# Two RWKV layers in float32: mixing and decay products as pairs of 64-row matmuls, ten small tanh, and new orders of work

## What was changed

- The inner side is laid out in two halves of 64 partitions. Each half of `lor` has the 32 rows of a part and 32 rows of ones; `lor` now has a block of 224 columns for each of the five parts.
- A mixing product is four matmuls with 64 rows instead of four with 128. Two after each other use the upper and the lower 64 rows and write to different PSUM banks.
- The table `w2` holds output chunks 0 and 1 in its upper half, 2 and 3 in its lower half.
- The first product of the decay makes its 64 results twice, on 128 partitions, so that its second product can also be done as pairs of 64-row matmuls. Its tanh covers 128 partitions.
- The tanh of the low-rank parts, one instruction on 96x448, is ten on 32x224.
- The lists of all engines are in new orders, the opening and the end too.

The core of the diff:

```diff
-        lor = sb("lor", P, 2 * N)
+        lor = sb("lor", P, MIX * N)
...
-        tdt = v_x[0:DD, 0:N]
+        tdt = v_x[:, 0:N]
...
@@ lora_mm
-                for m in range(2):
+                for m, ranks in ((0, P), (1, DM)):
                     for c in range(CH):
-                        mm = nc.tensor.matmul(ps_m[0:ROWS, 0, m * N:(m + 1) * N], w1[:, c, m * ROWS:(m + 1) * ROWS], cols(xx, c),
+                        mm = nc.tensor.matmul(ps_m[0:ranks, 0, m * N:(m + 1) * N], w1[:, c, m * P:m * P + ranks], cols(xx, c),
                                               start=(c == 0), stop=(c == CH - 1))
@@ mix_mm
-                for m in range(CH):
-                    mm = nc.tensor.matmul(chunk(ps_m, m), w2[:, j, m * P:(m + 1) * P],
-                                          lor[:, (j // 3) * N:(j // 3 + 1) * N], start=True, stop=True)
+                for m in range(2):
+                    for g in range(2):
+                        rows = slice(g * ROWT, (g + 1) * ROWT)
+                        mm = nc.tensor.matmul(chunk(ps_m, 2 * g + m), w2[rows, j, m * P:(m + 1) * P],
+                                              lor[rows, j * N:(j + 1) * N], start=True, stop=True)
@@ decay_mm
-                    mm = nc.tensor.matmul(ps_x[0:DD, 0, 0:N], td1[:, c, :], cols(xm[0], c), start=(c == 0), stop=(c == CH - 1))
+                    mm = nc.tensor.matmul(ps_x[:, 0, 0:N], td1[:, c, :], cols(xm[0], c), start=(c == 0), stop=(c == CH - 1))
                 mm.then_inc(td_done, 1)
                 for h in range(2):
                     hold_x(h, exp_done, nth(2, s, h + 1))
-                    for m in range(2 * h, 2 * h + 2):
-                        mm = nc.tensor.matmul(chunk(ps_x, m), td2[0:DD, m * P:(m + 1) * P], tdt, start=True, stop=True)
-                    mm.then_inc(w_done, 1)
+                for m in range(2):
+                    for h in range(2):
+                        rows = slice(h * DD, (h + 1) * DD)
+                        mm = nc.tensor.matmul(chunk(ps_x, 2 * h + m), td2[rows, m * P:(m + 1) * P], tdt[rows, :], start=True, stop=True)
+                        if m:
+                            mm.then_inc(w_done, 1)
@@ the list of TensorE, slot
-                do(c_turn_mm, s - 2)
-                do(bonus_mm, s - 1)
-                do(sum_mm, s - 1, 5)
+                do(sum_mm, s - 1, 6)
                 do(mix_mm, s + 1, 1)
-                do(sum_mm, s - 1, 6)
                 do(decay_mm, s + 1)
+                do(mix_mm, s + 1, 2)
                 do(sum_mm, s - 1, 7)
-                do(mix_mm, s + 1, 2)
...
                 do(gate_mm, s + 1)
                 do(lora_mm, s + 2)
                 do(sum_mm, s, 4)
+                do(bonus_mm, s)
+                do(sum_mm, s, 5)
                 do(mix_mm, s + 2, 0)
+                do(c_turn_mm, s - 1)
@@ ScalarE
-                act_on(lor[0:ROWS, :], ps_m[0:ROWS, 0, 0:2 * N], ACT.Tanh).then_inc(lora_act, 1)
+                for j in ORDER:
+                    row = j * DM % P
+                    for g in range(2):
+                        ins = act_on(lor[g * ROWT:g * ROWT + DM, j * N:(j + 1) * N],
+                                     ps_m[row:row + DM, 0, (j // 4) * N:(j // 4 + 1) * N], ACT.Tanh)
+                ins.then_inc(lora_act, 1)
...
-                act_on(tdt, ps_x[0:DD, 0, 0:N], ACT.Tanh).then_inc(td_act, 1)
+                act_on(tdt, ps_x[:, 0, 0:N], ACT.Tanh).then_inc(td_act, 1)
```

More of the change, by code:

```diff
@@ L42 @@
 DM, DD, MIX = 32, 64, 5
-ROWS = 3 * DM
+ROWT = 2 * DM
 ORDER = (1, 0, 2, 3, 4)
@@ L131, in rwkv_kernel @@
         usel = u_flat[:, :].rearrange("p (q n m) -> p q n m", q=CH, n=BTH)
[L132 to L135, removed]
+        LW1, LW2 = 0, CH * MIX * DM
+        LTD1 = LW2 + MIX * E // 2
+        LTD2 = LTD1 + CH * P
+        lora = sb("lora", P, LTD2 + E // 2)
         w1 = lora[:, LW1:LW2].rearrange("p (c n) -> p c n", c=CH)
@@ L425, in opening @@
                 do(load_x, 0)
-                do(load_wa, 0, 1)
+                do(load_s0, 0)
+                do(load_pa, 0)
                 do(load_con, 0)
-                do(load_pa, 0)
+                do(load_wc, 0, 0)
                 do(load_att, 0)
-                do(load_wc, 0, 1)
                 do(load_lora, 0)
-                do(load_pc, 0)
-                do(load_wa, 0, 3)
+                do(load_pg, 0)
                 do(load_x, 1)
@@ L436, in opening @@
                 do(load_wa, 0, 0)
-                do(load_wc, 0, 3)
+                do(load_wa, 0, 3)
                 do(load_att, 1)
-                do(load_s0, 0)
+                do(load_wc, 0, 2)
+                do(load_wa, 0, 1)
                 do(load_v, 0, 0)
-                do(load_wc, 0, 2)
+                do(load_x, 2)
                 do(load_v, 0, 1)
-                do(load_x, 2)
                 do(load_v, 0, 2)
                 do(load_v, 0, 3)
+                do(load_u, 0)
@@ L446, in opening @@
                 do(load_v, 0, 4)
                 do(load_v, 0, 5)
-                do(load_wc, 0, 0)
-                do(load_u, 0)
-                do(load_pg, 0)
+                do(load_att, 2)
+                do(load_wc, 0, 3)
+                do(load_pc, 0)
+                do(load_wc, 0, 1)
             def slot(s):
-                do(weights, s - 2, 7)
-                do(weights, s - 2, 9)
                 do(load_v, s - 1, 6)
+                do(load_v_bh, s - 1)
                 do(load_v, s - 1, 7)
+                do(weights, s - 1, 3)
@@ L458, in slot @@
+                do(load_v, s - 1, 8)
                 do(load_gate, s - 2)
-                do(weights, s - 1, 3)
-                do(load_v_bh, s - 1)
-                do(load_v, s - 1, 8)
-                do(weights, s - 2, 14)
[L463 to L466, removed]
-                do(load_s0, s)
-                do(store_o, s - 2)
-                do(load_v, s - 1, 11)
-                do(load_o, s - 2)
@@ L485, in slot @@
-                do(weights, s - 1, 8)
-                do(load_v, s, 3)
+                do(load_v, s - 1, 9)
+                do(store_o, s - 2)
+                do(load_v, s - 1, 10)
+                do(load_o, s - 2)
+                do(weights, s - 1, 5)
+                do(load_v, s - 1, 11)
+                do(weights, s - 1, 6)
+                do(store_x, s - 3)
+                do(load_v, s - 1, 12)
+                do(weights, s - 2, 14)
+                do(load_residual, s - 2)
+                do(load_v, s - 1, 13)
@@ new lines, in slot @@
+                do(load_v, s - 1, 14)
+                do(load_x, s + 2)
+                do(load_v, s - 1, 15)
+                do(weights, s - 1, 12)
+                do(load_att, s + 2)
+                do(weights, s - 1, 7)
+                do(load_v, s, 0)
+                do(load_ffn, s - 2)
+                do(load_s0, s)
+                do(weights, s - 1, 8)
+                do(load_v, s, 1)
+                do(load_v, s, 2)
+                do(weights, s - 1, 9)
+                do(load_v, s, 3)
@@ L490, in closing @@
             def closing():
-                do(load_v_bh, 13)
                 do(load_gate, 12)
+                do(load_ffn, 12)
+                do(weights, 13, 12)
                 do(load_v, 13, 6)
-                do(load_s0, 14)
-                do(weights, 12, 7)
+                do(weights, 14, 10)
                 do(load_v, 13, 7)
                 do(load_v, 13, 8)
+                do(load_v_bh, 13)
+                do(weights, 13, 8)
                 do(store_o, 12)
-                do(load_ffn, 12)
+                do(load_v, 13, 9)
                 do(load_o, 12)
-                do(weights, 12, 9)
-                do(load_att, 15)
-                do(load_v, 13, 9)
                 do(load_v, 13, 10)
                 do(load_v, 13, 11)
+                do(load_v, 13, 12)
                 do(store_x, 11)
-                do(load_v, 13, 12)
+                do(load_s0, 14)
+                do(load_residual, 12)
                 do(load_v, 13, 13)
                 do(load_v, 13, 14)
-                do(load_residual, 12)
                 do(load_v, 13, 15)
@@ L514, in closing @@
                 do(load_v, 14, 1)
-                do(weights, 14, 7)
                 do(load_v, 14, 2)
-                do(weights, 13, 3)
                 do(load_v, 14, 3)
+                do(weights, 14, 12)
                 do(load_v, 14, 4)
@@ L521, in closing @@
                 do(load_v, 14, 6)
+                do(weights, 13, 6)
+                do(weights, 14, 7)
+                do(weights, 13, 5)
                 do(load_v, 14, 7)
-                do(weights, 14, 9)
                 do(load_v, 14, 8)
-                do(weights, 13, 5)
                 do(load_v, 14, 9)
+                do(load_v, 14, 10)
+                do(load_s0, 15)
+                do(store_o, 13)
+                do(weights, 13, 7)
+                do(weights, 14, 3)
+                do(load_gate, 13)
                 do(load_v_bh, 14)
```

(174 more changed lines are left out.)

180 lines of the change are left out of this document (78 added, 102 removed).

## The program it belongs to

```python
xa = _ln(x, ln1_w, ln1_b)
sx = previous token of xa - xa
xxx = jnp.tanh((xa + sx * maa_x) @ maa_w1).reshape(b, l, 5, DM)     # DM = 32
xxx = jnp.einsum('blfd,fde->blfe', xxx, maa_w2)
xm = xa[:, :, None] + sx[:, :, None] * (maa_stack + xxx)
xk, xw, xv, xr, xg = (xm[:, :, j] for j in range(5))
w = jnp.exp(-jnp.exp(time_decay + jnp.tanh(xw @ td_w1) @ td_w2))    # inner width DD = 64
r, k, v = xr @ Wr.T, xk @ Wk.T, xv @ Wv.T
g = jax.nn.silu(xg @ Wg.T)
# a step of the scan over tokens:
a = k_t[..., :, None] * v_t[..., None, :]
out = jnp.einsum('bhi,bhij->bhj', r_t, u * a + s)
s = a + w_t[..., :, None] * s
# then a norm by head, times g, @ Wo.T, residual, second norm, and a gated product pair (Wfk, Wfr, Wfv)
```

## Baseline

| | |
|---|---|
| time, median of 3 runs | 1354.4 us (1354.01 to 1356.4) |
| the profiled execution: time, span | 1358.01 us, 1356.2 us |
| granted TensorE clock, mean | 0.981 |
| TensorE matmul busy | 1251.4 us, 92%, 7360 instructions |
| TensorE weight load busy | 921.9 us, 68% |
| VectorE busy | 1150.5 us, 85% |
| ScalarE busy | 674.4 us, 50% |
| GpSimd busy | 847.9 us, 63% |

### One profiled run, no edit

One profiled execution on the slowest core, in us unless ns is written; L12 is line 12 of the kernel. 1 busy time (PEld: TensorE's weight loads), 2 busy tenths in 40 slices (PEclk: granted clock), 3 DMA queues, 4 the chain that ended last, 5 costly groups with the idle time before them and its releaser, 6 DMA issues.

```text
span 1356.2 us, 20444 instructions
## 1 busy us (share of the span) xinstructions
PE 1251.4 (92%) x7360; PEld 921.9 (68%) x7360; DVE 1150.5 (85%) x1187; ACT 674.4 (50%) x1362; POOL 847.9 (63%) x644
## 2 busy tenths in 40 slices
PE   4999899999999999999999999999999999987766
PEld 3887677686767678676776867677686766764424
DVE  2499998998989899998989989898998999999710
ACT  3434354644555464455546446554644646453543
POOL 1488587585848757684874858487485847666401
PEclk9999999999999999999999999999999999998888
DMA  7475655555646555874656647455654636656210
GB/s 281 135 219 159 175 158 158 163 155 136 177 122 161 154 163 164 248 228 137 170 152 191 190 127 231 140 161 155 161 155 126 175 106 167 178 140 174 82 54 14
DMA packets 256660, 215.06 MB, mean 159 GB/s; under 512 B 107184, under 2 KB 240432, under 8 KB 254256
## 3 DMA queue, kind: packets, MB, share of 16 engines
q1 hardware_dynamic: 204336, 191.75, 49.6%
q10 hardware_dynamic: 52224, 22.02, 5.9%
HBM read 176.99 MB, written 36.70 MB: 158 GB/s over the span
## 4 chain that ended last, share of the span: by engine, by line
PE 51%; DVE 30%; ACT 9%; issue 6%; DMA 2%; POOL 1%; SPq 1%; ACTq 0%; DVEq 0%
PE ps_x L760 18%; PE ps_x L769 16%; DVE ring L1088 14%; PE ps_m L809 7%; DVE ring L1097 6%; PE ps_w L857 3%; ACT xn_c L1394 2%; DVE x L1150 2%; ACT L1394 2%; PE ps_x L823 2%; PE ps_x L818 2%; DVE xm L1079 2%; PE ps_w L877 1%; DVE ovar L1130 1%; DVE sx L1064 1%
## 5 line engine op out<-in xcount | busy, mean ns | idle before, releaser
L608 POOL TENSOR_TENSOR ring<-key,v_rep 128x888 f32<-128x888 f32 x256 | 533.3, 2083 | 72.5 <-DMA v_rep<-v_chan 72.0
L1088 DVE TENSOR_TENSOR_SCAN ring<-ps_d,ring 128x448 f32<-128x448 f32 x512 | 527.4, 1070 | 0.0
L1097 DVE TENSOR_TENSOR ring<-ring,ps_r 128x896 f32<-128x896 f32 x256 | 275.3, 1075 | 34.0 <-ACT ps_r L1394 31.6
L615 POOL TENSOR_TENSOR xm<-xm,xa 128x896 f32<-128x896 f32 x80 | 164.3, 2054 | 128.4 <-DVE xm L1079 128.4
L809 PE MATMUL ps_m<-lor,lora 128*128 128x224 f32 x640 | 142.1, 365 | 27.5 <-ACT lor L1394 21.5
L809 PEld LDWEIGHTS ps_m<-lor,lora 128*128 128x128 f32 x640 | 114.9, 189 | 57.4 <-ACT lor L1394 28.2
L629 POOL TENSOR_TENSOR xm<-xm,xa 128x896 f32<-128x896 f32 x16 | 30.8, 1927 | 196.4 <-ACT xm L1394 196.4
L857 PE MATMUL ps_w<-ring,con 128*32 128x224 f32 x2048 | 123.3, 361 | 3.3 <-DVE o_bh L1123 2.0
L1394 ACT ACT_TABLE_LOAD x80 | 102.6, 1283 | 40.1 <-PE ps_x L769 24.5
L769 PE MATMUL ps_x<-w_o,o_ch 128*112 128x512 f32 x256 | 115.7, 605 | 7.2 <-DVE o_ch L1145 7.2
L760 PE MATMUL ps_x<-xk,w_fk 128*128 128x224 f32 x512 | 105.6, 367 | 9.5 <-POOL xk L620 9.5
(11 more groups left out here) (81 smaller groups left out, 1701.0 us busy)
## 6 DMA issues: line engine op xcount, KB each, us to landing
v_rep<-v_chan SPq DMA_DIRECT2D x1024, 112.0 KB, 2.7
v_chan<-v_x ACTq DMA_DIRECT2D x16, 448.0 KB, 3.2
v_head<-v_x ACTq DMA_DIRECT2D x32, 224.0 KB, 5.0
g_mid<-gate ACTq DMA_DIRECT2D x16, 448.0 KB, 3.3
v_bh<-v_head SPq DMA_DIRECT2D x16, 448.0 KB, 4.8
gate<-g_mid SPq DMA_DIRECT2D x16, 448.0 KB, 3.9
o_head<-o_bh SPq DMA_DIRECT2D x16, 448.0 KB, 2.7
o_ch<-o_head SPq DMA_DIRECT2D x16, 448.0 KB, 4.0
```

Of the source, the lines that this page charges most:

```text
L608: nc.gpsimd.tensor_tensor(tile_of(i)[:, :, :, 1:T], key_b, v_rep[:, n % VRING].rearrange("p q (j t) -> p j q t", t=T)[:, :, :, 0:T - 1], A ...
L615: nc.gpsimd.tensor_tensor(by_seq(xm[n % 2][:, :]), by_seq(xm[n % 2][:, :]), now(xa), ALU.add).then_inc(xm_ready, 1)
L1088: ins = nc.vector.tensor_tensor_scan(state, decay, state, 0.0, ALU.mult, ALU.add)
L1097: tt(tile, tile, rec_b.unsqueeze(1).broadcast_to([P, PAIR, CH * T]), ALU.mult).then_inc(read_done, 1)
```

## On the chip

Change in run time: -2.8%.

The changed kernel takes 1318.96 us (median of 4 runs, 1315.21 to 1320.46) against 1355.4 us before: a ratio of 0.9721, 95% interval 0.9708 to 0.9734, 36 us less. The profiled execution spans 1318.2 us.

The account below looks back on a forecast made before the run. TensorE sets the pace before; after the change VectorE's 71.8 us a step, plus 4.5% waiting, bounds it at about 75.2 us. Saving 3.7 us in 14 steps, 52 us off 1355.4, gives 1302 us, range 1278 to 1342.

Parts of the forecast that it names:

- the main cause: Mixing and decay products: two 64-row tiles run side by side, halving their 8.9 and 1.8 us of TensorE a step.
- The forecast of 75.2 us a slot: Steady-state step: VectorE's 71.8 us of work plus 4.5% of waiting gives about 75.2 us, 3.7 us less than 78.9.
- TensorE's work falls by 5.4 us a slot: Mixing and decay products: halves save 4.5 and 0.9 us, taking TensorE's work from about 77.0 to 71.6 us a step.
- VectorE's work is then the floor: Steady-state step: VectorE's 71.8 us of work limits it once TensorE falls to about 71.6 us.
- the longer tanh costs nothing beyond that: Before the first mixing product: ten tanh add up to 3.0 us of ScalarE a step, priced at nothing beyond 4.5% waiting.
- The count of 14 slots at 3.7 us: Whole kernel: 14 of 16 steps gain 3.7 us each, 52 us in all; filling and draining gain little.
- The slower rival: Mixing and decay products: row tiles gain nothing, half the longer tanh chain exposed, 1.5 us in 14 steps: 1375 us; slower 0.09.

## Looking back

### Why the prediction was right, and which of its steps were not

The forecast was 1302 us, range 1278 to 1342; the measured time is 1318.96 us. The direction and the main cause were right. The forecast of 75.2 us a slot met the measured 75.3 by luck: it came from a wrong floor, on top of a saving that was put too large. The number of slots that gain in full was too high, at the change of layer and at the ends, and most of the 17 us that are missing lie there.

**The main cause.** Pairs of 64-row matmuls on the two halves of the array run at once. With every instruction of the same shape but all on one half, the kernel took 1382.39 us in place of 1318.96, and one mixing product 1.78 us in place of 1.03. The profiled executions are 60 us apart; 31 of them lie in the ten slots of steps 4 to 14 and 23 in the filling, where the clock also was lower. With the new orders already there, the new products and tanh take the ratio to the kernel before from 0.9924 to 0.9721, 27 us; the new orders alone take it from 1 to 0.9924 (1348.3 us). The two hang together: in the old orders the new products and tanh cost 38 us.

**The step "TensorE's work falls by 5.4 us a slot" was too large.** It fell by 3.6, from 76.93 to 73.36 us. The prediction halved the whole time of a product, but not all of it halves. A product of the kernel before and the start of what follows it, from the timeline (start, length in us):

```profile
580.38 1.78 PE L809 MATMUL ps_m<-lor,lora 128*128 128x224 f32 x8 [1.58 <-ACT lor L1394]
582.00 0.93 PE L779 MATMUL ps_x<-con,xn_c 112*128 112x112 f32 x8
```

The start of a slot of the changed kernel:

```profile
352.27 1.03 PE L825 MATMUL ps_x<-v_x,lora 64*128 64x224 f32 x8 [0.45 <-ACT v_x L1396]
353.13 0.92 PE L809 MATMUL ps_m<-lor,lora 64*128 64x224 f32 x8
...
361.81 1.03 PE L809 MATMUL ps_m<-lor,lora 64*128 64x224 f32 x8
362.77 6.32 PE L758 MATMUL ps_x<-xk,w_fk 128*128 128x224 f32 x32
369.02 1.03 PE L809 MATMUL ps_m<-lor,lora 64*128 64x224 f32 x8
```

From 361.81 to 362.77 us the product holds the engine for 0.96 us, where it held it for 1.62 before (580.38 to 582.00): 0.66 us less, where half would be 0.81. In the trace the second pair starts 293 ns behind the first, the third and the fourth 189 ns, and the product behind waits some 0.28 us in place of 0.19. At that rate five mixing products, with the decay's (1.71 to 0.86 us), give 4.15 us a slot; some of that is lost again in longer full-height products next to them (32 instructions in 6.15 to 6.25 us in place of 6.05 to 6.15). The Trainium skill, TensorEngine Tiling (Array Packing), Key Properties, says that a change of tiling mode drains TensorE. The trace agrees as far as each entry into the 64-row form costs about 0.1 us: the first instruction of such a product shows 453 ns, the others 349, and the product that follows another of this form (353.13 us above) has no such start and shows 0.92 us in place of 1.03.

**The step "VectorE's work is then the floor" was wrong.** The prediction took 71.8 us of VectorE work and 4.5% of waiting as the slot (75.0 by these figures, given as 75.2). The measured 75.3 us are made of something else: 73.3 us of TensorE's work and 2.1 us in its four short waits for ScalarE. With half of each mixing product left out, and VectorE's list as it was, TensorE had 1.9 us less and the slot fell by 1.2 us to 74.1, below what was to be the floor. With VectorE's receptance products cut by an eighth the slot stayed at 75.2 us, though that cut did not lower VectorE's busy time (1127.0 us against 1127.2), and so says less. That busy time was no fixed amount of work either, since part of it is waiting for GpSimd (below).

**The step "the longer tanh costs nothing beyond that" held in the steady state only.** In the new orders the first mixing product waits at most 0.6 us for the tanh in 400 to 1000 us, against 1.6 before, although ten tanh of 348 ns stand in place of one of 539. The cover is the work that the new order puts between. Without it, new products and ten tanh in the old orders, the kernel took 1395.58 us, and with only two of the ten tanh 1348.43: the other eight, with the lower clock that stood beside the waiting (0.944 on average against 0.964), cost 47 us there. In the filling of the changed kernel the cover is missing: up to step 4 TensorE waited 10.6 us for this tanh, up to 3.7 at once, against 4.1 us before. The prediction took the orders for cover alone and gave them no gain. They had one, since they also hide the old tanh: a slot of 77.3 us in place of 79.0 with the old products.

**The count of 14 slots at 3.7 us missed the ends.** Its 52 us were to come from 14 slots. The ten slots of steps 4 to 14 gave 33.3 us and not 37, since those around the change of layer are longer (80.0, 75.9 and 76.0 us, against 79.1, 79.8 and 78.9 before). What follows gave 8.5 and the filling cost 3.8, together 4.7 us where four slots were to give 15. The first 40 us, before and then after:

```profile
0.00:40.00 40.00, 21.64 (x96) 18.21 (x97) 10.52 (x19) 12.47 (x23) 7.89 (x8) 1.00 0.63 239
```

```profile
0.00:40.00 40.00, 18.61 (x70) 13.10 (x71) 10.19 (x18) 13.62 (x30) 6.14 (x8) 0.87 0.59 220
```

TensorE was busy 3 us less in them, and from 27 to 37 us the granted clock was at its lower level, 1.2 GHz; before, it was at 2.4 GHz through the whole stretch. The drop stands beside the first exposed tanh; the first mixing product there took 1.86 us in place of 1.03:

```profile
27.53 1.86 PE L809 MATMUL ps_m<-lor,lora 64*128 64x224 f32 x8 [3.67 <-ACT lor L1396]
```

In 20 to 27 us TensorE had been busy 3.9 us, against 5.2 in the kernel before. Up to step 4 the clock was at the lower level for 27 us in all, against 3 before. The old products with the new orders kept 1.00 here, while every kernel with the new products and tanh fell. What of them lowers it was not isolated.

**The slower rival,** row tiles that follow one another, did not come true. Forced, by putting all instructions on one half, it was dearer (1382 us) than its price of 1375.

Left open: which piece of ScalarE's list is late in those four waits. TensorE's idle time in a slot was 0.7 us beside 77.7 us of work (all on one half), 0.45 beside 76.9 (new orders, old products and tanh), 2.1 beside 73.3 (the changed kernel), 2.7 beside 71.4 (half of each mixing product left out). So a saving on TensorE no longer shows in full, and a chain through ScalarE as a second limit was neither shown nor ruled out.

### What to carry to other kernels

Products with a contraction of 64 or less are worth laying out on both halves of the array when TensorE sets the pace; for a product as short as these count 0.6 of the old time (0.96 us of 1.62), not half, since its start and its end are not halved. If the new layout splits an activation in front of the product into many small ones, the new order has to be made with it: the same products lost 38 us in the old order. To find the engine that sets a slot, trim one engine's work and compare slots, not total times: two of the trims here moved the total by the filling or by a change of layer. Look too whether the trim lowered that engine's busy time at all.

### What the runs showed of the hardware that was not expected

**VectorE's busy time contains waiting for GpSimd.** In the kernel before, the residual add took 3.06 us or more in 12 of 16 cases, where it takes 1.23 alone. The timeline at one of them (start, length):

```profile
490.64 2.08 POOL L608 TENSOR_TENSOR ring<-key,v_rep 128x888 f32<-128x888 f32 x1
490.74 3.06 DVE L1150 TENSOR_TENSOR x<-x,xn_c 112x1024 f32<-112x1024 f32 x1
...
492.65 1.21 POOL L606 COPY ring<-s 128x8 f32<-128x8 f32 x1
493.73 1.07 DVE L1097 TENSOR_TENSOR ring<-ring,ps_r 128x896 f32<-128x896 f32 x1
```

The add begins 0.1 us behind GpSimd's product (490.64 us) and ends 1.1 us after that has ended; GpSimd's next copy, 0.20 us elsewhere in the same stretch, lasts until the add is done. VectorE's operations with one input in PSUM keep their time beside GpSimd (the receptance product: 1075 and 1077 ns on average in the two kernels, never over 1.1 us). In the new orders 13 of the 16 adds do not begin behind a running product of GpSimd and take 1.20 to 1.23 us; the whole group fell from 42.5 to 22.0 us. The rows of before and after (count, shortest/median/longest in ns):

```profile
L1150 DVE TENSOR_TENSOR x<-x,xn_c x16: 1197/3060/3083, 175.1 to 1310.3; 112x1024 f32<-112x1024 f32 x16
```

```profile
L1152 DVE TENSOR_TENSOR x<-x,xn_c x16: 1200/1226/3058, 182.8 to 1273.3; 112x1024 f32<-112x1024 f32 x16
```

The Trainium skill, SBUF — State Buffer, SBUF: two separate sides, says that VectorE and GpSimd share a port pair as an exclusive lock, which a VectorE operation with two SBUF inputs takes too, against a GpSimd operation that reads SBUF: whichever starts first holds it to its end. The trace agrees: 3.06 us against 1.23, and the copy held up behind it. It was not shown that this waiting costs any time of the kernel: with the new orders alone the same group also fell to 22.0 us, and the 9 us gained there were not traced to it.

**Two halves need no alternating issue.** Four matmuls in the order upper, upper, lower, lower ran in pairs just as alternating ones did (1.03 us a product, 1316.79 us in all). The traces do not name the half of an instruction, but with all of them on the upper half none ran in pairs (1.78 us a product). So the instruction that started 13 ns after the first, an upper one, must be a lower one: it was issued behind four upper ones and started ahead of three of them.
